# Self-attention with queries and keys projected transposed, rotated along the free axis, and scored in rows of 32

## The chip, the cores and the metric

The kernel runs on one core of one Trainium2 chip. Its engines are TensorE (PE; its weight loads are PEld), VectorE (DVE), ScalarE (ACT), GpSimd (POOL) and SyncE (SP, which here only issues DMAs). The metric is the device time of one execution in microseconds.

## The reference

One decoder layer on x of 4 x 1024 tokens with 256 channels: segmented self-attention, cross-attention on 77 context tokens, and a mixture of 8 experts with a shared one; after each, the result is added to x and layer-normalised. The change touches self-attention alone:

```python
x = seq * jax.lax.rsqrt(jnp.mean(seq * seq, axis=-1, keepdims=True) + RMS_EPS) * g
q, k, v = jnp.split(x @ w_qkv.T, 3, axis=-1)            # 16 heads of 64
q, k = (_rope(q), _rope(k))                             # t * cos + rot(t) * sin, pairs of channels
# 32 segments of 128 tokens; 16 memory keys and values go ahead of each segment's own
scores = jnp.einsum('bhid,bhjd->bhij', q, k) * scale    # masked: key <= query, or memory
out = jnp.einsum('bhij,bhjd->bhid', jax.nn.softmax(scores, axis=-1), v)
out = out.reshape(b * w, SEG, HEADS * DIM_HEAD) @ w_out.T
```

## The kernel before

The 4096 tokens are 32 segments of 128; four segments are a tile of 512. Self-attention works segment by segment, cross-attention and the router tile by tile, one tile behind, and the experts come last, from about 1060 us on. All engines walk through one list of steps, ATTENTION, and each takes from it what is its own, in order. `ORDER` (line 57) is the list for one segment s: a step is a letter and a number, and a capital means the segment before s. `mixed` (line 116) strews the steps of cross-attention evenly over four segments; in the first segments there are none yet.

The steps of one segment, with the lines in which they run:

- x: two transposes of x (L1100), split into a high and a low half of 16 bits (ACT L1339, DVE L1218).
- p0 to p5: projections in chunks of 512 columns, each six matmuls with 512 columns (L1110): two chunks of queries, two of keys, two of values. Tokens stand on the partitions. Since x is not normalised here, the rotation's table is scaled by each token's factor (step g, DVE L1199), and so are the values (ACT L1344).
- The rotation of p0 to p3: three products on DVE (L1230, L1232, L1233), their sum on POOL (L1044).
- r0 to r3: four transposes each, so that the channel stands on the partitions (L1116), copied out by ACT (L1353 for queries, L1349 for keys).
- s0 to s3: four heads each. Two causal masks of 288 columns start the sum (L1128), then products with 64 rows, one head in the upper and one in the lower half of the array (L1132). DVE takes the extremum of a row (L1238), ACT the exp of each head with its sum (L1361).
- n: one over the sums (DVE L1246) times the probabilities (POOL L1053, L1055). t: their transposes (L1139, ACT L1371). m: the transposes of the probabilities of the memory keys (L1143, ACT L1367).
- a: probabilities times values (L1153 for the memory, L1162), split by ACT (L1376) and DVE (L1251). y: the output projection, twelve matmuls with 256 columns each (L1171), added to x by DVE (L1260).

A product on TensorE takes a bank of a ring of eight, in the order of the list; a step waits until its banks are free. `a` also waits for all copies of `m` and of `v`. In cross-attention L656 and L673 are the last transposes and the router, L597 the queries, L609 the scores, L617 the transposes of probabilities (ACT L864), L629 their product, L859 the exp.

## Time and profile before

| | |
|---|---|
| median of 3 runs | 1518.81 us (1513.79 to 1522.55) |
| the profiled execution | 1529.66 us, span 1527.6 us |
| mean granted TensorE clock | 0.959 |
| busy: PE, DVE, ACT, POOL | 91%, 54%, 54%, 44% of the span |

The span is the time from the first to the last instruction of the profiled execution. In a timeline row, the first number is the start in us from the span's start and the second how long the merged instructions took; the shape is out<-in; the bracket is the engine's idle time before it and what released it. Matmuls overlap, so the length of a row of them reaches into the next; the distance between two starts tells what a group costs TensorE. In a lines row, count, busy us and mean ns of one are followed by the idle time before them.

### The profile page before, as it was taken

To read this page: it belongs to the slowest core of one execution; us is meant where nothing else is said; L and a number is where in the kernel's file an instruction comes from. 1 tells how busy PE (TensorE), PEld (TensorE's weight loads), DVE (VectorE), ACT (ScalarE), POOL (GpSimd) and SP (SyncE) were. 2 spreads that over 40 slices of the span, in tenths; PEclk is the share of its full clock that TensorE was granted. 3 is DMA by queue.
4 is the path that set the end of the run, shared out by engine and by line. 5 is a ranking of instruction groups with operands and counts; after the bars stand their busy time and mean duration, and the time that the engine had idled before them with its cause. 6 is when DMAs were issued, how large, how long until landed. Compare 5 with 4: busy or idle time off the path is not lost. (4 is left out here: it accounts for less than half of the span.)

```text
span 1527.6 us, 30199 instructions
## 1 busy us (share of the span) xinstructions
PE 1393.8 (91%) x10360; PEld 992.4 (65%) x10360; DVE 827.7 (54%) x2103; ACT 830.9 (54%) x2365; POOL 667.5 (44%) x744
## 2 busy tenths in 40 slices
PE   3899999999999999989989999998988899999965
PEld 1566677677767667755766776685566677776633
DVE  4555564665655566475635657543543544555354
ACT  4566665765566666645646656654534344445422
POOL 2455564554464455445435545432641350431172
PEclk9999999999999999979998999999999999999987
DMA  7081101101300210110011002004752452453241
GB/s 209 1 274 46 42 22 54 35 22 42 101 21 21 69 42 22 54 37 22 21 54 35 21 32 74 12 1 135 247 173 67 151 182 83 138 159 111 90 128 55
DMA packets 100639, 118.59 MB, mean 78 GB/s; under 512 B 17942, under 2 KB 88899, under 8 KB 100496
## 3 DMA queue, kind: packets, MB, share of 16 engines
q1 hardware_dynamic: 80480, 75.80, 15.7%
q10 hardware_dynamic: 13872, 24.09, 4.8%
q0 software_dynamic: 6144, 16.79, 3.5%
q8 instruction: 91, 1.49, 0.4%
q14 instruction: 52, 0.43, 0.1%
HBM read 64.61 MB, written 52.04 MB: 76 GB/s over the span
## 5 line engine op out<-in xcount | busy, mean ns | idle before, releaser
L1110 PE MATMUL ps_work<-w_qkv_split,x_transposed_split 128*128 128x512 f16 x1152 | 287.7, 391 | 14.9 <-DVE x_transposed_split L1218 8.9
L1361 ACT ACTIVATE probs<-ps_work,score_bias 128x144 f32<-128x144 f32 x512 | 187.8, 380 | 148.9 <-DVE score_bias L1238 148.9
L1044 POOL TENSOR_TENSOR roped<-rot_cos,rot_sin 128x512 f32<-128x512 f32 x128 | 165.7, 1295 | 143.5 <-DVE rot_sin L1233 143.4
L1053 POOL TENSOR_TENSOR probs<-probs,sum_reciprocal 128x512 f32<-128x512 f32 x128 | 137.7, 1076 | 139.0 <-DVE sum_reciprocal L1246 138.9
L1110 PEld LDWEIGHTS ps_work<-w_qkv_split,x_transposed_split 128*128 128x128 f16 x1152 | 110.3, 100 | 134.8 <-issue 34.9
L1230 DVE TENSOR_TENSOR rot_cos<-ps_work,rope_scaled 128x512 f32<-128x512 f32 x128 | 87.7, 685 | 84.9 <-PE ps_work L1110 72.0
L1238 DVE TENSOR_REDUCE score_bias<-ps_work 128x2 f32<-128x288 f32 x256 | 104.4, 449 | 52.9 <-PE ps_work L1132 52.1
L1542 POOL DMA_INDIRECT x_scores<-values_by_expert,pair_place x64 | 63.7, 996 | 144.9 <-DMA values_by_expert<-pairs_out 98.1
L1646 DVE SCALAR_TENSOR_TENSOR silu_gate<-ps_m,silu_gate 128x352 f32<-128x352 f32 (+2 forms) x102 | 57.3, 562 | 117.2 <-PE ps_m L1610 71.7
L541 POOL TENSOR_TENSOR x_scores<-x_scores,x_max 128x1232 f32<-128x1232 f32 x32 | 72.0, 2249 | 99.5 <-DVE x_max L726 99.4
L1361 ACT ACTIVATION_READ_ACCUMULATOR probs<-ps_work,score_bias 128x1 f32 x512 | 104.7, 204 | 0.0
L1371 ACT COPY probs_transposed<-ps_work 128x512 f32<-128x512 f32 x128 | 76.1, 595 | 45.0 <-PE ps_work L1139 42.3
L1629 PE MATMUL ps_m<-w_down_split,x_then_y 128*128 (+1 forms) x702 | 90.5, 274 | 9.8 <-DVE pairs_transposed_split L1679 9.1
L1132 PE MATMUL ps_work<-k_transposed,q_transposed 64*128 64x144 f32 x1024 | 98.8, 312 | 0.0
L1171 PE MATMUL ps_work<-w_out_split,ads_out_transposed_split 128*128 128x256 f16 x768 | 97.3, 278 | 0.0
L1171 PEld LDWEIGHTS ps_work<-w_out_split,ads_out_transposed_split 128*128 128x128 f16 x768 | 76.5, 100 | 24.6 <-issue 4.5
L1610 PE MATMUL ps_m<-w_gate_split,pairs_transposed_split 128*128 x468 | 85.6, 320 | 6.5 <-ACT pairs_out L1771 5.9
L1732 ACT ACTIVATE silu_gate<-ps_m 128x352 f32<-128x352 f32 (+2 forms) x102 | 50.3, 494 | 75.6 <-PE ps_m L1610 39.9
L1132 PEld LDWEIGHTS ps_work<-k_transposed,q_transposed 64*128 64x128 f32 x1024 | 71.0, 188 | 31.0 <-issue 31.0
L1529 POOL DMA_INDIRECT tokens_by_expert<-x_to_scatter,pair_place x64 | 63.5, 992 | 57.9 <-DVE tile_expert L822 31.1
L1067 POOL TENSOR_TENSOR expert_weights_split<-expert_weights,expert_weights_split 128x768 f16<-128x768 f32 x27 | 44.4, 1644 | 99.8 <-ACT expert_weights L1335 99.8
L1610 PE MATMUL ps_m<-w_up_split,pairs_transposed_split 128*128 x468 | 85.0, 319 | 1.4 <-DVE x_then_y L1688 1.4
(224 smaller groups left out, 2989.9 us busy)
## 6 DMA issues: line engine op xcount, KB each, us to landing
expert_split<-expert_weights_split ACTq DMA_DIRECT2D x27, 384.0 KB, 2.6
tokens_by_expert<-zero_rows SPq DMA_DIRECT2D x2, 4992.0 KB, 26.0
x_then_y<-tokens_by_expert SPq DMA_DIRECT2D x78, 128.0 KB
values_by_expert<-pairs_out SPq DMA_DIRECT2D x78, 128.0 KB
x_then_y<-in_x SPq DMA_DIRECT2D x8, 512.0 KB, 4.0
x_rows<-x_heads_then_x SPq DMA_DIRECT2D x8, 512.0 KB, 4.9
x_split_rows<-x_transposed_split SPq DMA_DIRECT2D x8, 512.0 KB, 2.8
acc<-x_rows SPq DMA_DIRECT2D x8, 512.0 KB, 5.3
```

The source lines that it names most:

```text
L541: pool.tensor_tensor(x, x, bcast(c.mx[:, t % 2, :].rearrange("p (g h) -> p g h", g=KD), 3, NCTX), ALU.subtract).then_inc(c.s_sub, 1)
L1044: pool.tensor_tensor(roped[:, k, :, :].rearrange("p h (s j) -> p s h j", s=2), rot_a[:, k % 2, :].rearrange("p (s h j) -> p s h j", s=2, h=8),
L1053: pool.tensor_tensor(prob[:, heads, 0:SEG], prob[:, heads, 0:SEG], bcast(rc[:, heads], 2, SEG), ALU.mult).then_inc(s_norm, 1)
L1110: ins = pe.matmul(at, xT[:, s % 2, zx, h, :], wqkv[:, zw, h, ch * 512:(ch + 1) * 512], start=(h == 0 and z == 0), stop=(h == KD - 1 and z ...
L1132: ins = pe.matmul(out[z][:, p * NK:(p + 1) * NK], qT[half, cur, 2 * k + p, :], kt[half, cur, 2 * k + p, :], start=False, stop=(p == 1))
L1171: ins = pe.matmul(at[:, 0:D], oT[:, zo, 4 * k + j, :], wo[:, zw, 4 * (j // 2) + 2 * k + j % 2, :], start=(j == 0 and z == 0), stop=(j == 3 ...
L1230: dve.tensor_tensor(rot_a[:, k % 2, :].rearrange("p (q j) -> p q j", q=16), at.rearrange("p (q j) -> p q j", q=16), bcast(cos, 1, 16), ALU ...
L1238: dve.tensor_reduce(nm[:, 4 * k:4 * k + 4].rearrange("p (h z) -> p z h", z=2)[:, z, :], c.slot(use + z)[:, 0:2 * NK].rearrange("p (h k) -> ...
L1361: ins = act.activation(prob[:, head, :], c.slot(use + z)[:, p * NK:(p + 1) * NK], ACT.Exp, bias=nm[:, head:head + 1], scale=-1.0, accum_ou ...
L1371: act.copy(pT[:, 4 * k:4 * k + 4, :], at.rearrange("p (h t) -> p h t", h=4)).then_inc(drained, 1)
L1610: ins = pe.matmul(ps_m[:, u % 4, 0:I], xq[:, q % 2, zx, k, :], w_e, start=(k == 0 and p == 0), stop=(k == KD - 1 and p == 2))
L1629: ins = pe.matmul(at[:, 0:D], hQ[0:m, q % 2, zh, n * P:(n + 1) * P], w_t, start=(n == 0 and p == 0), stop=(n == len(IT) - 1 and p == 2))
```

## The change

Queries and keys are projected with the weights as the resting operand and two segments of x as the moving one (step q, eight for a pair of segments, twelve matmuls with 256 columns each), so that the result has the channel on the partitions and the token along the free axis. For that x is normalised before its transposes (step u on ACT), and the table of angles is loaded once, in eight DMAs, transposed by TensorE (16 transposes, step c) and kept. The rotation becomes three SCALAR_TENSOR_TENSOR on DVE with a table that no longer depends on the segment, and POOL's sum goes straight into the queries and keys. Steps r, their transposes and copies are gone.

A head's 64 channels are now 32 first and 32 second components of its pairs, four heads beside each other on 128 partitions, each with 32 rows. A score is the sum of two products with 32 rows. Step s makes eight heads in four banks: four masks and 16 products (before: four heads in two banks, twice two). DVE and ACT take the first two banks in step s and the other two in step e.

There are two lists now, EVEN and ODD, for a segment's place in its pair: the projections of both segments of the next pair stand in ODD, x's transposes in EVEN. The memory keys come in 16 small DMAs instead of 4.

```diff
-BEFORE = "w0 x0 x1 g w1 p0 w2 p1 w3 p2 r0 w4 p3 r1 w5 p4 r2 p5 r3 wo x0 x1".split()
-ORDER = "g0 T2 s0 p0 n0 p1 T3 M1 s1 p2 r0 n1 A0 s2 t0 r1 p3 Y0 n2 t1 m0 s3 r2 p4 Y1 x0 n3 p5 x1 r3".split()
+
+
+
+
+
+
+
+
+BEFORE = "c0 c1 c2 c3 u0 u1 w0 x0 x1 x2 x3 w1 q0 q1 q2 w2 q3 w3 q4 w4 q5 q6 w5 q7 v0 v1 wo".split()
+EVEN = "s0 T2 e0 T3 M1 A0 n0 v0 n1 Y0 s1 v1 e1 Y1 u0 t0 n2 u1 t1 n3 m0 x0 x1 x2 x3".split()
+ODD = "s0 T2 e0 q0 T3 q1 M1 A0 n0 q2 n1 Y0 q3 s1 q4 e1 Y1 q5 v0 n2 t0 q6 n3 t1 q7 m0 v1".split()
...
+    for step in BEFORE if s < 0 else (EVEN, ODD)[s % 2]:
+        kind, k = step[0], step[1:]
+        if kind == "w":
+            yield ("w", len(CHUNKS) if k == "o" else int(k))
+            continue
+        k, pair = int(k), s // 2 + 1
+        if kind == "c":
+            yield ("c", 0, k)
+        elif kind in "ux":
+            n, k = (2 * pair + k, 0) if kind == "u" else (2 * pair + k // KD, k % KD)
+            if n < SEGS:
+                yield (kind, n, k)
+        elif kind == "q":
+            if 2 * pair < SEGS:
+                yield ("q", pair, k)
+        else:
+            n = s + 1 if kind == "v" else s - 1 if kind.isupper() else s
+            if 0 <= n < SEGS:
+                yield (kind.lower(), n, k)
...
-USES = {kind: 1 for kind in "x p r t m y ck cv cb tx cq cs ca cw to co t2 cr kp".split()}
-USES["a"] = USES["cs"] = USES["s"] = 2
+USES = {kind: 1 for kind in "c x q v t m y ck cv cb tx cq cs ca cw to co t2 cr kp".split()}
+USES["a"] = USES["cs"] = 2
+USES["s"] = 4
...
+        angles = sb("cos_sin_by_token", [P, 2, TB * TT])
+        xs = sb("x_normed", [P, 2, D])
+        xT = sb("x_transposed_split", [P, 2, 2, KD, 2 * SEG], F16)
...
-        roped = sb("roped", [P, 4, 8, DH])
-        qT = sb("q_transposed", [P, 2, H // 2, SEG])
-        kt = sb("k_transposed", [P, 2, H // 2, NK])
+        qT = sb("q_rotated", [P, 2, 2, H // 4, SEG])
+        kt = sb("k_rotated", [P, 2, 2, H // 4, NK])
...
+            for u in range(2):
+                for r in range(4):
+                    sp.dma_start(rope[:, :, u, r, :], dram["rope"][0:TB * TT, u, :].rearrange("(n p) j -> p n j", p=P)).then_inc(s_angles, 16)
...
+                if kind == "q":
+                    r, k = step[1:]
                     pool.wait_ge(*rw.done(USE[step]))
-                    pool.tensor_tensor(
-                        roped[:, k, :, :].rearrange("p h (s j) -> p s h j", s=2),
-                        rot_a[:, k % 2, :].rearrange("p (s h j) -> p s h j", s=2, h=8),
-                        rot_b[:, k % 2, :].rearrange("p (s h j) -> p s h j", s=2, h=8),
-                        ALU.add).then_inc(s_roped, 1)
+                    if r > 0:
+                        for e in range(4):
+                            pool.wait_ge(*rw.full(USE["s", 2 * r - 1, k // 4] + e))
+                    dst = (qT, kt)[k % 2][:, :, :, k // 2, 0:SEG]
+                    at = (8 * r + k) % 2
+                    pool.tensor_tensor(dst.rearrange("p b u t -> p u b t"),
+                                       rot_a[:, at, :].rearrange("p (u b t) -> p u b t", u=2, b=2),
+                                       rot_b[:, at, :].rearrange("p (u b t) -> p u b t", u=2, b=2), ALU.add).then_inc(s_roped, 1)
...
-                if kind == "p":
...
+                if kind == "q":
+                    r = s
                     if k == 0:
+                        for b in range(2):
+                            for h in range(KD):
+                                pe.wait_ge(*rw.done(USE["x", 2 * r + b, h]))
+                    if r == 0:
+                        pe.wait_ge(s_wlo, k // 4 * 2 + k % 2 + 1)
+                    first = (k % 2 * 2 + k // 4) * 512 + k // 2 % 2 * P
+                    for u in range(2):
+                        cols = slice(first + u * 256, first + u * 256 + P)
                         for h in range(KD):
-                            pe.wait_ge(*rw.done(USE["x", s, h]))
+                            for z, (zw, zx) in enumerate(PASSES):
+                                ins = pe.matmul(at[:, u * 256:(u + 1) * 256], wqkv[:, zw, h, cols], xT[:, r % 2, zx, h, :],
+                                                start=(u == 0 and h == 0 and z == 0), stop=(u == 1 and h == KD - 1 and z == 2))
...
-                if kind == "r":
-                    pe.wait_ge(s_roped, s * 4 + k + 2)
-                    for p in range(4):
-                        ins = pe.transpose(at[:, p * P:(p + 1) * P], roped[:, k, 2 * p:2 * p + 2, :], ident[:, :])
...
+                    pe.wait_ge(s_roped, s // 2 * 8 + 4 * k + 4)
+                    out = [c.slot(use + e) for e in range(4)]
+                    for e in range(4):
+                        pe.matmul(out[e][:, 0:2 * NK], identb[:, :], cmask[:, :, :], start=True, stop=False)
+                    for j in range(2):
+                        for u in range(2):
+                            for e in range(4):
+                                own = slice(32 * e, 32 * e + 32)
+                                ins = pe.matmul(out[e][:, j * NK:(j + 1) * NK], qT[own, cur, u, 2 * k + j, :],
+                                                kt[own, cur, u, 2 * k + j, :], start=False, stop=(j == 1 and u == 1))
+                                if j == 1 and u == 1:
+                                    ins.then_inc(rw.filled[(use + e) % c.slots], 1)
...
+                if kind == "q":
+                    r, k = step[1:]
+                    i = 8 * r + k
                     dve.wait_ge(*rw.full(use))
-
-                    dve.wait_ge(s_roped, n * 4 + max(k, 1))
-                    t = at.rearrange("p (s h j) -> p s h j", s=2, h=8)
-                    b = rot_b[:, k % 2, :].rearrange("p (s h j) -> p s h j", s=2, h=8)
-                    cos, sin, neg = (rope_r[:, n % 2, m, :] for m in range(3))
-                    dve.tensor_tensor(rot_a[:, k % 2, :].rearrange("p (q j) -> p q j", q=16),
-                                      at.rearrange("p (q j) -> p q j", q=16), bcast(cos, 1, 16), ALU.mult)
-                    dve.tensor_tensor(b[:, 0], t[:, 1], bcast(neg, 1, 8), ALU.mult)
-                    dve.tensor_tensor(b[:, 1], t[:, 0], bcast(sin, 1, 8), ALU.mult).then_inc(drained, 1)
-                if kind == "s":
+                    if i < 2:
+                        dve.wait_ge(*rw.done(USE["c", 0, TB * NB // 2 - 1]))
+                    else:
+                        dve.wait_ge(s_roped, i - 1)
+                    own = slice(2 * r % (TB * NB) * SEG, 2 * r % (TB * NB) * SEG + 2 * SEG)
+                    cos, sin = angles[:, 0, own], angles[:, 1, own]
+                    t, a, b = (at_.rearrange("p (u t) -> p u t", u=2) for at_ in (at, rot_a[:, i % 2, :], rot_b[:, i % 2, :]))
+                    scale = (-SCALE, 1.0)[k % 2]
+                    dve.scalar_tensor_tensor(out=a, in0=t, scalar=scale, in1=bcast(cos, 1, 2), op0=ALU.mult, op1=ALU.mult)
+                    dve.scalar_tensor_tensor(out=b[:, 0], in0=t[:, 1], scalar=-scale, in1=sin, op0=ALU.mult, op1=ALU.mult)
+                    dve.scalar_tensor_tensor(out=b[:, 1], in0=t[:, 0], scalar=scale, in1=sin, op0=ALU.mult, op1=ALU.mult
+                                             ).then_inc(drained, 1)
...
+                if kind == "u":
+                    n = step[1]
+                    T, b = divmod(n, NB)
+                    act.wait_ge(s_rms, 2 * T + 2)
+                    if n >= 2:
+                        act.wait_ge(*rw.full(USE["x", n - 2, KD - 1]))
+                    act.activation(xs[:, n % 2, :], c.xy[:, T % 3, b, :], ACT.Copy, scale=rstd[:, n:n + 1]).then_inc(s_xs, 1)
...
+                if kind in "se":
                     s, k = step[1:]
-                    for z in range(2):
-                        act.wait_ge(s_bias, (s * 4 + k) * 2 + z + 1)
-                        for p in range(2):
-                            head = 4 * k + 2 * p + z
-                            ins = act.activation(prob[:, head, :], c.slot(use + z)[:, p * NK:(p + 1) * NK], ACT.Exp,
-                                                 bias=nm[:, head:head + 1], scale=-1.0, accum_out=sums[:, head:head + 1])
-                        ins.then_inc(rw.drained[(use + z) % c.slots], 1)
+                    use = USE["s", s, k]
+                    for e in (0, 1) if kind == "s" else (2, 3):
+                        act.wait_ge(s_bias, (s * 2 + k) * 4 + e + 1)
+                        for j in range(2):
+                            own = 8 * k + 4 * (e // 2) + 2 * j + e % 2
+                            ins = act.activation(prob[:, own, :], c.slot(use + e)[:, j * NK:(j + 1) * NK], ACT.Exp,
+                                                 bias=nm[:, own:own + 1], scale=-1.0, accum_out=sums[:, own:own + 1])
+                        ins.then_inc(rw.drained[(use + e) % c.slots], 1)
```

TensorE's rows of segment 1 before, from its first scores to its output projections (the counts are products as written; those with f32 operands run as two instructions each):

```order
L1128 MATMUL ps_work<-causal_mask,identity_bf 128x288 x2
L1132 MATMUL ps_work<-k_transposed,q_transposed 128x144 x4
L1110 MATMUL ps_work<-w_qkv_split,x_transposed_split 128x512 x12
L1139 MATMUL ps_work<-identity,probs 128x128 x4
L1143 MATMUL ps_work<-identity,mem_probs 128x128
L1128 MATMUL ps_work<-causal_mask,identity_bf 128x288 x2
L1132 MATMUL ps_work<-k_transposed,q_transposed 128x144 x4
L1110 MATMUL ps_work<-w_qkv_split,x_transposed_split 128x512 x6
L1116 MATMUL ps_work<-identity,roped 128x128 x4
L1153 MATMUL ps_work<-mem_probs_transposed,mem_v_blocks 128x128 x8
L1162 MATMUL ps_work<-probs_transposed,values 64x128 x16
```

And of segment 2 now, an even one, from its scores to its first output projection:

```order
L1147 MATMUL ps_work<-causal_mask,identity_bf 128x288 x4
L1152 MATMUL ps_work<-k_rotated,q_rotated 128x144 x16
L1159 MATMUL ps_work<-identity,probs 128x128 x8
L1163 MATMUL ps_work<-identity,mem_probs 128x128
L1173 MATMUL ps_work<-mem_probs_transposed,mem_v_blocks 128x128 x8
L1182 MATMUL ps_work<-probs_transposed,values 64x128 x16
L1136 MATMUL ps_work<-w_qkv_split,x_transposed_split 128x512 x6
L1191 MATMUL ps_work<-w_out_split,heads_out_transposed_split 128x256 x12
```

Between L1143 and L1153 stood a group of scores, a projection and transposes of the queries; between L1163 and L1173 stands nothing.

ScalarE's rows of the same segment 2 now, from the exps of its first scores to the copies of heads (a):

```order
L1381 ACTIVATE probs,probs_sum<-ps_work,score_bias 128x144 x4
L1391 COPY probs_transposed<-ps_work 128x512
L1381 ACTIVATE probs,probs_sum<-ps_work,score_bias 128x144 x4
L1391 COPY probs_transposed<-ps_work 128x512
L1387 COPY mem_probs_transposed<-ps_work 128x128
L1396 ACTIVATE heads_out_transposed_split<-ps_work 128x512 x2
```

And before, in segment 1:

```order
L1361 ACTIVATE probs,probs_sum<-ps_work,score_bias 128x144 x4
L1371 COPY probs_transposed<-ps_work 128x512
L1367 COPY mem_probs_transposed<-ps_work 128x128
L1361 ACTIVATE probs,probs_sum<-ps_work,score_bias 128x144 x4
L1323 ACTIVATE x_squared,mean_square<-x_then_y 128x256
L1353 ACTIVATE q_transposed<-ps_work 128x512
L1376 ACTIVATE heads_out_transposed_split<-ps_work 128x512 x2
```

The memory copy, which `a` waits for, stood behind four exps and now stands behind eight and both copies of probabilities.

## Rows read from the trace of the kernel before

**Rows 1.** The page: span, and TensorE's busy time, share and count.

```profile
span 1527.6 us, 30199 instructions
...
PE 1393.8 (91%) x10360; PEld 992.4 (65%) x10360; DVE 827.7 (54%) x2103; ACT 830.9 (54%) x2365; POOL 667.5 (44%) x744
```

**Rows 2.** Windows, segment 3 and segments 12-15: length, busy by engine, PEclk, DMA.

```profile
105.90:128.30 22.40, 21.83 (x184) 15.23 (x185) 11.75 (x31) 14.80 (x50) 11.69 (x13) 1.00 0.53 174
377.70:508.90 131.20, 128.29 (x984) 91.43 (x985) 74.95 (x204) 80.64 (x246) 66.84 (x72) 0.97 0.15 48
```

**Rows 3.** TensorE's timeline, segment 12: start, us, engine, line, operation.

```profile
378.72 2.76 PE L1110 MATMUL ps_work<-w_qkv_split,x_transposed_split 128*128 128x512 f16 x12
...
381.76 0.27 PE L1143 MATMUL ps_work<-identity,mem_probs 128*128 128x128 f32 x1
...
385.66 1.16 PE L1153 MATMUL ps_work<-mem_probs_transposed,mem_v_blocks 64*128 64x128 f32 x16
```

**Rows 4.** ScalarE's timeline in the same stretch.

```profile
379.31 0.38 ACT L1361 ACTIVATE probs<-ps_work,score_bias 128x144 f32<-128x144 f32 x1 [1.01 <-DVE score_bias L1238]
...
380.75 2.07 ACT L354 ACTIVATE x_heads_then_x<-x_then_y,ln_shift,ln_rstd 128x256 f32<-128x256 f32 x4
382.72 0.57 ACT L1371 COPY probs_transposed<-ps_work 128x512 f32<-128x512 f32 x1
383.19 0.28 ACT L1367 COPY mem_probs_transposed<-ps_work 128x128 f32<-128x128 f32 x1
```

**Rows 5.** TensorE's timeline inside segment 9.

```profile
302.91 0.65 PE L1116 MATMUL ps_work<-identity,roped 128*128 128x128 f32 x4
303.40 1.46 PE L1110 MATMUL ps_work<-w_qkv_split,x_transposed_split 128*128 128x512 f16 x6
304.70 1.47 PE L1171 MATMUL ps_work<-w_out_split,ads_out_transposed_split 128*128 128x256 f16 x12
306.10 0.79 PE L609 MATMUL ps_work<-ctx_k_blocks,xq_transposed 64*128 64x308 f32 x4
...
310.95 0.42 PE L1128 MATMUL ps_work<-causal_mask,identity_bf 128*128 128x288 bf16 x2
311.30 0.76 PE L1132 MATMUL ps_work<-k_transposed,q_transposed 64*128 64x144 f32 x8
311.99 0.39 PE L1110 MATMUL ps_work<-w_qkv_split,x_transposed_split 128*128 128x512 f16 x1
```

**Rows 6.** Lines view of TensorE, 41.7 to 1042.6 us: count | busy, mean.

```profile
L1116 PE MATMUL ps_work<-identity,roped 128*128 128x128 f32 x496 | 77.3, 279 | 0.0
```

**Rows 7.** TensorE's timeline, product of probabilities and values, segment 10.

```profile
319.14 1.16 PE L1153 MATMUL ps_work<-mem_probs_transposed,mem_v_blocks 64*128 64x128 f32 x16
320.23 1.97 PE L1162 MATMUL ps_work<-probs_transposed,values 128*64 128x128 f32 x32
322.13 0.79 PE L609 MATMUL ps_work<-ctx_k_blocks,xq_transposed 64*128 64x308 f32 x4
```

**Rows 8.** Timeline of the start, ScalarE and VectorE.

```profile
13.40 1.32 ACT L1311 ACTIVATE w_qkv_split<-x_probs_transposed,rms_gain_scaled 128x512 f16<-128x512 f32 x2
...
41.17 0.23 DVE L1214 TENSOR_SCALAR causal_mask<-causal_mask 128x288 bf16<-128x288 bf16 x1
```

**Rows 9.** Lines view of VectorE, 41.7 to 1042.6 us.

```profile
L1230 DVE TENSOR_TENSOR rot_cos<-ps_work,rope_scaled 128x512 f32<-128x512 f32 x124 | 84.9, 685 | 83.3 <-PE ps_work L1110 72.0 <-issue 11.2
...
L1251 DVE SCALAR_TENSOR_TENSOR ads_out_transposed_split<-ps_work,ads_out_transposed_split 128x512 f16<-128x512 f32 x62 | 42.2, 690 | 59.2 <-ACT ads_out_transposed_split L1376 59.0
```

**Rows 10.** Lines view of ScalarE, the same stretch.

```profile
L864 ACT COPY x_probs_transposed<-ps_work 128x512 f32<-128x512 f32 (+1 forms) x84 | 44.6, 538 | 14.3 <-PE ps_work L617 12.5 <-issue 1.8
...
L859 ACT ACTIVATE x_scores<-x_scores 128x1232 f32<-128x1232 f32 x28 | 35.1, 1254 | 2.4 <-POOL x_scores L541 2.4
```

**Rows 11.** A long wait in TensorE's timeline.

```profile
668.95 0.80 PE L664 MATMUL ps_work<-chosen_either,rank_lower 128*128 128x128 f32 x2 [5.94 <-DVE chosen_before L796]
```

**Rows 12.** The window around it, PEclk third from the end.

```profile
665.30:675.60 10.30, 6.65 (x27) 4.17 (x28) 6.87 (x29) 2.15 (x9) 1.29 (x2) 0.50 0.24 78
```

More of the change, by code:

```diff
@@ L133, in attention_steps @@
     work = [("load", 0), ("ss", 0, 0), ("ss", 0, 1), ("ss", 0, 2), ("ss", 0, 3)]
[L134 to L135 removed]
+    work += [("sr", 0)] + list(segment_steps(-1))
     own = []
```

148 lines of the change are left out of this document (51 added, 97 removed).

## The prediction

> **What bounds the kernel now.** I read the page's shares first, then the windows view, then the timeline of TensorE and of ScalarE inside one tile. TensorE (PE) is busy 91% of a span of 1527.6 us [rows 1]. In the tile of segments 12 to 15 it is busy 128.3 of 131.2 us, and in segment 3, which has no cross-attention work mixed in, 21.8 of 22.4 us; ScalarE (ACT) stands at 80.6 and 14.8 there [rows 2]. So between the first scores (41.7 us) and the last (about 1043 us) the length is TensorE's own work plus some 3 us of waits a tile. That TensorE hardly waits is a property of the order: the short transpose of the memory probabilities (L1143) starts at 381.76 and the product that needs its copy (L1153) only at 385.66, with scores, a projection and two transpose groups between [rows 3]. ScalarE makes that copy at 383.19 [rows 4], so it is early by 2 us.
>
> **TensorE work, term by term** (stage after the first scores, 31 segments unless said).
> 1. Transposes of queries and keys go: one group of four runs from 302.91 to 303.40, 0.49 us [rows 5], 0.44 where no tiled product stands ahead of it; I take 0.46. 496 of them stand after the first scores [rows 6], 124 groups: -57 us.
> 2. Projections of queries and keys: a chunk for one segment was six matmuls with 512 columns, 303.40 to 304.70, 1.30 us; a new one for two segments is twelve with 256, half as many chunks. The output projection is twelve with 256 columns: 304.70 to 306.10, 1.40 us [rows 5]. The price of a new step against two old half-steps is thus 0 to +0.10 us, over 120 steps 0 to +12; I take +4. All of segment 1's are now made before the first scores: -5.
> 3. Scores. Four heads cost two masks (310.95 to 311.30, 0.35) and eight instructions in 64-row tiles (311.30 to 311.99, 0.69) [rows 5]: 1.04, or 4.16 a segment. Two tiles work side by side: sixteen instructions take 1.09 us (L1153) and thirty-two 1.90 (L1162) [rows 7], so a round of two costs about 0.12 and the rest, 0.2, is going into the tiled form and out. Now eight heads take four masks (0.59) and 32 instructions. If four row groups of 32 share a round, these are 8 rounds, 0.2 + 8 x 0.12 = 1.17, together 1.77, twice a segment: 3.54, so -0.62 x 32 = -20 us. If only two at a time share one, 16 rounds, 2.1 + 0.59 = 2.7: +40 us. The low end is 8 rounds at 0.10 (128 columns instead of 144, no more than that is in reach): -30. I take -20: both tiled forms in rows 7 keep every tile of the array at work, whichever way it is cut in two.
> 4. The start. The first scores wait for the mask, whose last touch ends at 41.4 [rows 8]; ScalarE splits the first weights at 13.40 [rows 8]. Ahead of that now stand four copies of the angles (0.6 each) and two normalisations (0.4 each), +3.2, and VectorE has eight rotations of 1.3 us instead of four before it reaches the mask, +5; some of both lies in waits it has there today. 0 to +12, I take +5. The table of angles comes in eight DMAs of 1,024 pieces of 128 bytes, on SP's queue ahead of the small weights and beside the weight loads on ACT's; TensorE can transpose nothing of x until they have landed. This is what the upper end holds.
>
> Sum of TensorE's terms: -57 + 4 - 5 - 20 + 5 = -73 us.
>
> VectorE's rotation turns from TENSOR_TENSOR (685 ns on 512 elements) into SCALAR_TENSOR_TENSOR, which takes 690 on the same size from PSUM [rows 9]: nothing. It loses the scaling of the table. GpSimd writes the sum straight into q and k, same size: nothing, in either direction under 30 us of an engine that is not the bound. ScalarE loses four copies a segment of 0.6 and gains one of 0.4: -64 us of its time, none of it on the path today. TensorE hides all of these; that cover goes in part, as follows.
>
> **The wait that is added.** In the new order the product of probabilities and values (L1173, "A") stands right behind the transpose of the memory probabilities, and in an even segment nothing but transposes lies between the scores and it; in an odd one only two projections. A waits for ScalarE's copy, and ScalarE is in order: four exps of the scores, copy, four more exps, copy, memory copy. The chain from a segment's first mask: scores 1.8; exps begin 0.6 after the scores end (378.72 to 379.31) and four take 1.44 (379.31 to 380.75) [rows 3, 4]; copy 0.6, exps 1.45, copy 0.6, memory copy 0.3 [rows 4]: A can start at 6.8. TensorE has until then 1.8 + 0.44 + 0.44 + 0.11 = 2.8 in an even segment and 5.5 with two projections in an odd one. Wait: 4.0 and 1.3 us.
> With cross-attention mixed in, both sides get more. By the four segments of a tile: the one with the last transposes and router has ScalarE +2.4 (four operations) and +1 (two DMA issues), A at 10.2, TensorE 5.5: 4.7. The next has ScalarE's normalisation of four blocks (2.07 [rows 4]) and the issues, A at 9.9, TensorE 5.5: 4.4. The third has two copies of 0.6 and the issues, A at 9.0, TensorE 3.7: 5.3. The fourth has the exp of 1.25, three copies of 0.54 [rows 10] and the issues, A at 10.6; TensorE has a product of 20 matmuls (2.4) and three transpose groups, 9.0: 1.6. Sum 16. Near the end of even segments x's transposes wait for the normalised x, which ScalarE makes behind both halves of the second scores (2 us), and in the third segment a cross-attention product waits for copies held up there (3 us): 5 more, 21 a tile. A wait taken early makes the next one shorter, and the hand sum has every copy at full length, so I take 18, less the 3 to 4 of today: +14 in each of seven tiles, +98. The first segments without cross-attention: two pairs with 7 against 1: +10. Bounds: 0 (the mixing hides it, as today) and +150 (21 a tile, nothing given back).
> These waits also cost clock. Ahead of L664 TensorE waited 5.94 us [rows 11], and from 665.30 to 675.60 its granted clock was 0.50, the lower of its two levels [rows 12]; half of the 10 us is lost. Twenty waits of 4 us could each cost 3 to 5, but much of it falls into stretches where ScalarE is waited for anyway: 0 to +75, I take +15, near the low end, since in the tile in rows 2 the clock stayed at 0.97 with its shorter waits.
>
> **Sum.** -73 + 98 + 10 + 15 = +50. The profiled execution took 1529.7 us (span 1527.6, 2 around it) and would take 1580; it lies 0.7% above the median of the runs, 1518.8. On the median I forecast 1569 us.
>
> A rule that speaks against the change: rows 7 show sixteen instructions of two tiles in 1.09 us, almost exactly two at once. The Trainium skill, TensorE: Matmul & The Clock Gate, section on the measured speedup against the span model, gives 3.07 times for four row tiles, not 4. By it, an estimate, the rounds of term 3 would be 1.3 times as long and the term about -1 instead of -20; no row here has four row tiles.
>
> **Rivals.**
> - Faster: the waits at A stay short. The place is A in each segment; the mechanism is that the cross-attention steps, and ScalarE's 64 us less work, let it run up to A before TensorE is there. For it: ScalarE is idle 50 us of the tile in rows 2. Against: it is not lack of capacity but a chain of 6.8 us with 2.8 us of cover. It decides from about 2.3 us of added wait a segment (73 / 32); with 35 us in all and no clock lost the time is 1518.8 - 73 + 35 = 1481 us.
> - Slower than forecast: row groups of 32 share a round only in pairs. Term 3 becomes +40, 60 more, part of it waits' cover: 1569 + 50 = 1619 us. For it: nothing here runs four. Against: both ways of cutting in two run side by side in full [rows 7].
> - No change: half the waits, 73 against 73: 1519.
> - That transposes remain is no rival: the order has no row of L1116 left.
>
> **How the numbers follow.** The forecast has 0.50 (its own range 1535 to 1610), the faster rival 0.28, the pairs 0.12, no change 0.07, and 0.03 for a clock lost at every wait (1640 and over). Two runs of this kernel tell about 0.5% apart, so faster than that has 0.28, within it 0.07, slower 0.65. The lower end 1472 takes in the faster rival with its own spread, and leaves out the full -73 with no wait at all (1446); the upper end 1640 takes in the pairs.
>
> **What would show it.** Right: TensorE's busy time falls by 60 to 80 us while its idle time between first and last scores rises past 120, most of it ahead of L1173, released by ScalarE's L1387; ScalarE's exps no longer wait most for VectorE; granted clock in the attention stage under 0.95. 32 score instructions and four masks take 1.8 us, 2.7 if the pairs are right. Wrong: idle ahead of L1173 under 50 us, or a tile of segments under 125 us. First scores before 42 or after 53 us would make term 4 wrong.

## The result, and the profile after

The changed kernel takes 1625.5 us (median of four runs, 1624.1 to 1629.1) where the kernel before took 1520.7 (1513.8 to 1523.3) on the same chip: 1.070 times, 95% interval 1.067 to 1.072. I forecast 1569, inside a range of 1472 to 1640. So it is slower, as forecast, but by 105 us instead of 50.

The page after, its span and the busy time of the engines (before: [rows 1]):

```profile
span 1624.0 us, 32749 instructions
...
PE 1386.9 (85%) x11656; PEld 1062.2 (65%) x11656; DVE 802.8 (49%) x2071; ACT 776.7 (48%) x2273; POOL 664.4 (41%) x744
```

TensorE is busy 7 us less in a span that is 96 us longer. ScalarE's work has shrunk by 54 us and is on the way all the same. The windows view: length, busy time of PE, PEld, DVE, ACT and POOL, then the granted clock (third from the end). Here is the stretch from the first scores to 20 us behind the start of the last segment's (the "stage" below). For the kernel before:

```profile
41.70:1042.60 1000.90, 958.21 (x7401) 682.44 (x7401) 570.25 (x1508) 612.42 (x1890) 496.92 (x547) 0.97 0.14 46
```

And after, followed by the tile of segments 12 to 15 (before: [rows 2]):

```profile
58.70:1136.60 1077.90, 940.59 (x8598) 739.99 (x8599) 539.24 (x1459) 551.74 (x1779) 484.65 (x538) 0.91 0.12 40
425.30:568.70 143.40, 126.28 (x1146) 101.47 (x1145) 73.70 (x201) 74.78 (x235) 66.47 (x73) 0.92 0.13 43
```

The tile has grown from 131.2 us [rows 2] to 143.4, and TensorE is busy 2 us less in it. To take the stage apart, I split TensorE's busy time by the granted clock of each stretch: half of what ran at the lower level (1.2 GHz) is lost, the rest is work at full clock. "Idle" is length less busy time. This table holds for every kernel below too; the loss is close to busy time times (1 − granted clock).

| kernel | first scores at | stage | work at full clock | idle | lost at half clock | median of the runs |
|---|---|---|---|---|---|---|
| before | 41.7 | 1000.9 | 929.0 | 42.7 | 29.2 | 1520.7 |
| after | 58.7 | 1077.9 | 856.8 | 137.3 | 83.8 | 1625.5 |
| b1_late_copy | 41.5 | 1154.7 | 925.9 | 159.8 | 69.0 | 1685.9 |
| a1_cover | 58.5 | 1053.6 | 853.1 | 128.7 | 71.8 | 1604.6 |
| a2_start | 49.0 | 1076.3 | 858.0 | 142.5 | 75.8 | 1618.9 |
| a3_fill | 60.6 | 1046.7 | 943.4 | 77.0 | 26.3 | 1596.3 |
| a9_copies_first | 60.6 | 1012.0 | 857.5 | 97.9 | 56.6 | 1552.9 |
| a4_order | 60.9 | 994.1 | 854.1 | 91.8 | 48.3 | 1536.0 |
| a5_order_start | 43.6 | 994.2 | 854.1 | 91.8 | 48.3 | 1526.4 |
| a7_early_n | 44.3 | 962.8 | 852.3 | 72.9 | 37.6 | 1486.5 |
| a8_fill_best | 43.4 | 950.0 | 898.7 | 37.6 | 13.7 | 1474.7 |

The change, stage by stage: start +17.0, work −72.2, idle +94.6, half clock +54.6, behind the stage +2.4: +96.4, the difference of the two spans.

The lines view of TensorE in the stage of the kernel after, for the groups with long waits ahead of them (count | busy, mean ns | idle before, and who ended it):

```profile
L630 PE MATMUL ps_work<-ctx_v_blocks,x_probs_transposed 128*128 128x136 f32 x560 | 80.0, 304 | 21.1 <-ACT x_probs_transposed L865 16.2 <-ACT probs L1381 4.9
...
L1173 PE MATMUL ps_work<-mem_probs_transposed,mem_v_blocks 64*128 64x128 f32 x496 | 45.4, 333 | 35.9 <-ACT mem_probs_transposed L1387 35.8
L610 PE MATMUL ps_work<-ctx_k_blocks,xq_transposed 64*128 64x308 f32 x224 | 45.2, 480 | 9.2 <-ACT probs L1381 9.2
...
L657 PE MATMUL ps_work<-identity,x_heads_then_x 128*128 128x128 f32 x54 | 13.3, 339 | 15.3 <-ACT x_heads_then_x L355 11.9 <-ACT probs_transposed L1391 2.9
L1107 PE MATMUL ps_work<-identity,x_normed 128*128 128x128 f32 x60 | 13.1, 307 | 14.6 <-ACT x_normed L1368 14.6
```

A (L1173) holds a quarter of the idle time. It waits 3 to 4.6 us in seven of 32 segments and 0.6 in most others. Most of the rest stands ahead of products of the cross-attention and of x's transposes. The releaser in all of these rows is ScalarE: over the stage, the waits that it ended rose from 26.5 us before to 113.6. In segment 2, TensorE and ScalarE (start, us, engine, line, operation):

```profile
100.18 0.65 PE L1147 MATMUL ps_work<-causal_mask,identity_bf 128*128 128x288 bf16 x4
...
100.77 1.26 PE L1152 MATMUL ps_work<-k_rotated,q_rotated 32*128 32x144 f32 x32
101.96 1.09 PE L1159 MATMUL ps_work<-identity,probs 128*128 128x128 f32 x8
...
102.89 0.27 PE L1163 MATMUL ps_work<-identity,mem_probs 128*128 128x128 f32 x1
...
103.98 0.59 ACT L1391 COPY probs_transposed<-ps_work 128x512 f32<-128x512 f32 x1
...
105.88 0.63 ACT L1391 COPY probs_transposed<-ps_work 128x512 f32<-128x512 f32 x1
106.35 0.34 ACT L1387 COPY mem_probs_transposed<-ps_work 128x128 f32<-128x128 f32 x1
106.94 2.08 PE L1173 MATMUL ps_work<-mem_probs_transposed,mem_v_blocks 64*128 64x128 f32 x16 [3.77 <-ACT mem_probs_transposed L1387]
```

The transpose of the memory probabilities is ready at 103.16. Its copy starts at 106.35, because eight exps and two larger copies stand ahead of it in ScalarE's queue. This is the chain of the forecast: A at 6.8 us from the segment's first mask (100.18), here 6.76. The windows behind the wait show its second price:

```profile
100.20:106.90 6.70, 2.96 (x46) 2.29 (x44) 1.69 (x5) 4.74 (x20) 2.23 (x3) 0.87 0.00 0
106.90:115.00 8.10, 8.06 (x67) 6.86 (x68) 1.53 (x4) 1.79 (x3) 1.06 (x2) 0.68 0.01 2
```

The granted clock falls during the wait and is 0.68 over the next 8 us, in which TensorE hardly stands still: another 2.6 us lost to a wait of 3.8. Behind each of the seven waits of 3 us or more ahead of A, the mean granted clock of the next 8 us is between 0.60 and 0.80. (A's sixteen instructions take 2.08 us here, 1.16 at full clock [rows 7].)

The start. The angles' DMAs on SP's queue, the first transposes, the last work ahead of the mask's sign on VectorE, and the first masks:

```profile
2.60 16.32 SPq L990 DMA_DIRECT2D probs_transposed<-in_rope x8
...
21.89 1.51 PE L1112 MATMUL ps_work<-identity,probs_transposed 128*128 128x128 f32 x6 [21.89 <-DMA probs_transposed<-in_rope]
...
56.03 2.29 DVE L1223 SCALAR_TENSOR_TENSOR w_out_split<-x_scores,w_out_split 128x2048 f16<-128x2048 f32 x1 [2.80 <-ACT w_out_split L1332]
58.24 0.23 DVE L1226 TENSOR_SCALAR causal_mask<-causal_mask 128x288 bf16<-128x288 bf16 x1
...
58.72 1.11 PE L1147 MATMUL ps_work<-causal_mask,identity_bf 128*128 128x288 bf16 x4 [5.15 <-DVE causal_mask L1226]
```

Eight DMAs keep SP's sequencer 16.3 us; the last of them lands at 21.8 us, and TensorE's list begins with their transposes, so its first instruction starts at 21.9 us, where the kernel before had its first at 7.25. ScalarE's first weight split moves from 13.4 [rows 8] to 26.9 us. SP's next loads, which wait for the last piece of the weights, go out at 20.6 us instead of 16.6. The slices are unequal: the first takes 0.51 us, the last two 5.65 and 3.69. In these windows from 2.6 us on, the DMA engines' share is the second number from the end. After:

```profile
2.60:10.00 7.40, 0.00 (x0) 0.00 (x0) 0.17 (x1) 0.00 (x0) 0.00 (x0) 1.00 1.05 219
10.00:19.00 9.00, 0.00 (x0) 0.00 (x0) 0.00 (x0) 3.32 (x9) 1.27 (x2) 1.00 1.09 319
```

The share was 0.74 and 0.72 in the same windows of the kernel before. My reading is that the DMA engines are full and the queue is held back behind them; no run here separates that from another reason. The Trainium skill, Perfetto Trace Analysis, "What DMA-bound means", reads such solid slices on the issuing engine as the making of descriptors. By that alone eight DMAs of one kind should take alike, and the last two took 11 and 7 times as long as the first. Its advice, larger descriptors, is part of what a2_start below tries.

### The profile page after: what moved, and what is told of

It is laid out like the page before. It is cut to its first block and busy times, and to the rows that moved or that the text cites. A ratio compares the mean times of both kernels' runs of the same rounds, so it can differ in the third digit from the quotient of the medians.

```text
span 1624.0 us, 32749 instructions
## 1 busy us (share of the span) xinstructions
PE 1386.9 (85%) x11656; PEld 1062.2 (65%) x11656; DVE 802.8 (49%) x2071; ACT 776.7 (48%) x2273; POOL 664.4 (41%) x744
## 5 line engine op out<-in xcount | busy, mean ns | idle before, releaser
L1127 PE MATMUL ps_work<-x_transposed_split,w_qkv_split 128*128 128x256 f16 x1536 | 197.0, 281 | 12.1 <-ACT probs L1381 4.7
L1127 PEld LDWEIGHTS ps_work<-x_transposed_split,w_qkv_split 128*128 128x128 f16 x1536 | 152.1, 101 | 43.9 <-issue 15.0
L1052 POOL TENSOR_TENSOR q_rotated<-rot_cos,rot_sin 128x512 f32<-128x512 f32 x64 | 82.6, 1291 | 151.6 <-DVE rot_sin L1247 151.0
L1245 DVE SCALAR_TENSOR_TENSOR rot_cos<-ps_work,cos_sin_by_token 128x512 f32<-128x512 f32 x128 | 88.0, 688 | 98.9 <-PE ps_work L1127 97.3
L1268 DVE SCALAR_TENSOR_TENSOR ads_out_transposed_split<-ps_work,ads_out_transposed_split 128x512 f16<-128x512 f32 x64 | 44.3, 692 | 184.6 <-ACT ads_out_transposed_split L1396 184.6
L1052 POOL TENSOR_TENSOR k_rotated<-rot_cos,rot_sin 128x512 f32<-128x512 f32 x64 | 82.0, 1281 | 43.1 <-DVE rot_sin L1247 42.9
L630 PE MATMUL ps_work<-ctx_v_blocks,x_probs_transposed 128*128 128x136 f32 x560 | 80.0, 304 | 21.1 <-ACT x_probs_transposed L865 16.2
L1136 PE MATMUL ps_work<-w_qkv_split,x_transposed_split 128*128 128x512 f16 x384 | 96.5, 389 | 1.4 <-DVE w_qkv_split L1219 1.4
L630 PEld LDWEIGHTS ps_work<-ctx_v_blocks,x_probs_transposed 128*128 128x128 f32 x560 | 75.4, 210 | 26.4 <-issue 24.2
L1152 PE MATMUL ps_work<-k_rotated,q_rotated 32*128 32x144 f32 x2048 | 88.1, 312 | 0.0
```

The costliest lines, as they stand in the source:

```text
L630: ins = pe.matmul(at[:, g * OG:(g + 1) * OG], c.pT[:, t % 2, g * NCH + ch, :], c.vbd[:, g, ch, :], start=(ch == 0), stop=(ch == NCH - 1))
L1052: pool.tensor_tensor(dst.rearrange("p b u t -> p u b t"), rot_a[:, at, :].rearrange("p (u b t) -> p u b t", u=2, b=2), rot_b[:, at, :].rea ...
L1127: ins = pe.matmul(at[:, u * 256:(u + 1) * 256], wqkv[:, zw, h, cols], xT[:, r % 2, zx, h, :], start=(u == 0 and h == 0 and z == 0), stop=( ...
L1136: ins = pe.matmul(at, xT[:, s // 2 % 2, zx, h, own], wqkv[:, zw, h, (4 + k) * 512:(5 + k) * 512], start=(h == 0 and z == 0), stop=(h == KD ...
L1152: ins = pe.matmul(out[e][:, j * NK:(j + 1) * NK], qT[own, cur, u, 2 * k + j, :], kt[own, cur, u, 2 * k + j, :], start=False, stop=(j == 1 ...
```

## Experiments

**Only the order, on the old products (b1_late_copy).** In the kernel before, the product A follows its copy at once:

```diff
-ORDER = "g0 T2 s0 p0 n0 p1 T3 M1 s1 p2 r0 n1 A0 s2 t0 r1 p3 Y0 ..."
+ORDER = "g0 s0 T2 s1 T3 M1 A0 p0 n0 p1 p2 r0 n1 s2 t0 r1 p3 Y0 ..."
```

> The kernel before, with one change: the mem-prob transposes' copy (M1) stands directly ahead of the value products A in each segment's list, behind both halves' scores, as in the changed kernel. All of TensorE's work is that of before. Theory 'waits' (the changed kernel loses by waits for ScalarE's chain of exponentials and copies, and by the half clock that follows them): 2 to 4 us of wait per segment ahead of A in most of 32 segments, 40 to 110 us more in all, so 1560 to 1630 us. Rival 'other work covers it' (A's place in the list costs nothing, the changed kernel's loss lies in its new products): within 10 us of the kernel before.

Measured: 1685.9 us, 1.108 times before (1.105 to 1.111), past the upper end of what I expected. What ended the waits ahead of its A (L1153), in us and times:

```profile
  ACT mem_probs_transposed L1367: 96.6, 32
```

The window over its stage:

```profile
41.50:1196.20 1154.70, 994.95 (x7348) 712.52 (x7348) 569.58 (x1500) 605.53 (x1865) 489.16 (x542) 0.93 0.12 39
```

All 32 segments wait for that copy, 3.0 us each, where the kernel before waits 1.1 us in all. So the place in the list alone costs more than the whole change, on unchanged products. The new products aren't needed to explain the waits. The list also moves the second scores forward, and 23 us of waits for the copies of k stand ahead of their masks, so not all of the 165 us belongs to A.

**Work between the copy and A (a1_cover).** Two q products in odd segments, the second scores in even ones. The edit moves copies too: in even segments T2 and T3 stand ahead of the scores, in odd ones T2:

```diff
-EVEN = "s0 T2 e0 T3 M1 A0 n0 v0 n1 Y0 s1 v1 e1 Y1 u0 t0 n2 u1 t1 n3 m0 x0 x1 x2 x3"
+EVEN = "T2 T3 s0 M1 e0 s1 e1 A0 n0 v0 n1 v1 Y0 u0 t0 n2 Y1 u1 t1 n3 m0 x0 x1 x2 x3"
-ODD = "s0 T2 e0 q0 T3 q1 M1 A0 n0 q2 ..."
+ODD = "T2 s0 T3 e0 M1 q0 q1 A0 n0 q2 ..."
```

> The changed kernel with other orders within a segment: in odd segments two q products (2.6 us of TensorE) stand between the mem-prob transpose and A, in even ones the second half's scores (1.8 us) do. Nothing is computed otherwise. Theory 'waits': the 36 us of idle time ahead of A fall under 8, and half-clock time with them; attention stage 40 to 80 us shorter, whole kernel 1545 to 1585 us. Rival 'the wait only moves' (ScalarE's chain as a whole is late, so the next product that needs it waits instead): idle time of the stage stays at 125 to 145 us and the time within 15 us of 1625.

Measured: 1604.6 us (1.055, 1.053 to 1.057). The waits ahead of A fall from 36 to 13 us, but idle time of the stage only from 137 to 129: 50 us now stand ahead of the masks (L1147; 11 in the changed kernel). Most of them end with ScalarE's exps, which free the banks of the first scores:

```profile
  ACT probs L1381: 34.6, 14
```

The time lies between the two expectations (up to 1585, from 1610), the idle time on the rival's side. Filling the gap in front of one product helps little when the filler itself waits for the same queue.

**Copies ahead of the exponentials, and nothing else (a9_copies_first).**

```diff
-EVEN = "s0 T2 e0 T3 M1 A0 n0 v0 ..."
+EVEN = "T2 T3 M1 s0 e0 A0 n0 v0 ..."
-ODD = "s0 T2 e0 q0 T3 q1 M1 A0 n0 q2 ..."
+ODD = "T2 T3 M1 s0 e0 q0 q1 A0 n0 q2 ..."
```

> The changed kernel with one move only: the last two prob transposes, the mem-prob transpose and with them their three copies stand ahead of the segment's scores and exponentials in both lists; in the odd list the first two q products stay between scores and A. Everything else in the lists is as in the changed kernel. If it is the place of these copies in ScalarE's queue that makes A wait, the 36 us ahead of A fall under 8, little comes back elsewhere, and the time falls by 35 to 65 us, to 1560 to 1590. If most of what a4_order gained came of its other moves (second scores right behind A, q products spread, x transposes between prob transposes), the time stays above 1600.

Measured: 1552.9 us (1.022, 1.020 to 1.024), 73 us less than the changed kernel by moving three steps, and 7 us below the range of 1560 to 1590 that I expected. Segment 2 again:

```profile
101.40 0.27 PE L1163 MATMUL ps_work<-identity,mem_probs 128*128 128x128 f32 x1
101.50 0.65 PE L1147 MATMUL ps_work<-causal_mask,identity_bf 128*128 128x288 bf16 x4
...
102.08 0.27 ACT L1387 COPY mem_probs_transposed<-ps_work 128x128 f32<-128x128 f32 x1
102.09 1.26 PE L1152 MATMUL ps_work<-k_rotated,q_rotated 32*128 32x144 f32 x32
103.28 1.16 PE L1173 MATMUL ps_work<-mem_probs_transposed,mem_v_blocks 64*128 64x128 f32 x16
```

The window from the masks on:

```profile
101.50:109.50 8.00, 7.50 (x104) 5.71 (x102) 2.99 (x8) 5.27 (x21) 1.45 (x2) 1.00 0.01 2
```

The copy now follows its transpose by 0.7 us instead of 3.5, A waits for nothing, and the clock stays at 1.00. In the whole execution A waits for its copy once, 1.0 us. The scores (1.8 us) now stand between the transpose and A as well, but the copy ends 0.7 us behind the transpose (102.35 against 101.67), so in this segment the queue and not this cover took the wait away. Three groups of the cross-attention wait less with it: L630 from 21.1 to 9.2, L610 from 9.2 to 4.8, L674 from 11.7 to 1.4. Idle time falls by 39 us, the loss at half clock by 27. Not everything went away, however. The transposes L657 and L1107, which wait for what ScalarE normalises, keep their 30 us (now 33). The prob transposes (L1159), of which two now stand at the segment's start, wait for GpSimd's normalising (1.5 us ahead of them in the changed kernel), so part of the waits did come back elsewhere:

```profile
L1159 PE MATMUL ps_work<-identity,probs 128*128 128x128 f32 x504 | 83.8, 296 | 21.3 <-POOL probs L1059 20.4 <-ACT probs L1381 0.7
```

**The clock apart from the waits (a3_fill).** Dummy products into a bank that the waiting step owns already:

```diff
+                if step in FILL:
+                    pe.wait_ge(*rw.free(USE[step]))
+                    for n in range(FILL[step]):
+                        pe.matmul(c.slot(USE[step])[:, 0:2 * NK], identb[:, :], cmask[:, :, :], start=True, stop=True)
```

> The changed kernel, with dummy products (identity by mask, 288 columns, 0.12 us each at full clock, into the bank that the step is about to fill) ahead of the 45 steps before which TensorE stood still for 0.9 us or more, for about 0.8 of each gap. The chain that TensorE waits for isn't made shorter. Theory 'the half clock comes of the waits': granted clock of the stage rises from about 0.92 to 0.96 or more, half-clock time falls from 187 us to under 90, and the time by 30 to 50 us to 1575 to 1595. Rival 'the half clock belongs to the new products' (narrow row groups, or work of some other kind): half-clock time stays above 160 us and the time between 1615 and 1640.

Measured: 1596.3 us (1.049, 1.046 to 1.051), 29 us less, though TensorE does some 87 us more of work in the stage:

```profile
60.60:1107.30 1046.70, 969.69 (x9255) 757.53 (x9256) 539.10 (x1459) 550.30 (x1779) 484.08 (x538) 0.97 0.13 42
```

The granted clock of the stage goes from 0.91 to 0.97, back to that of before, with the new products as they are; the time just missed the 1595 that I had as the upper end. Half-clock loss falls from 83.8 to 26.3. So this loss follows TensorE's pauses and not the narrow row groups. The fillers are no pure gain, since a filler that outlasts its gap delays the step: −60 of idle time, −57 of half clock and +87 of work is −31.

**The start alone (a2_start).** Four changes at once: one DMA for the table, replication on GpSimd, the small loads earlier, and x's transposes ahead of those of the angles:

```diff
-            for u in range(2):
-                for r in range(4):
-                    sp.dma_start(rope[:, :, u, r, :], dram["rope"][0:TB * TT, u, :].rearrange("(n p) j -> p n j", p=P)).then_inc(s_angles, 16)
-            sp.wait_ge(s_wq[len(CHUNKS) - 1], 16)
+            sp.dma_start(rows_in, dram["rope"][0:TB * TT, :, :].rearrange("(n p) c j -> p n c j", p=P)).then_inc(s_angles, 16)
+            sp.wait_ge(s_wq[2], 16)
...
+            pool.wait_ge(s_angles, 16)
+            for u in range(2):
+                pool.tensor_copy(rope[:, :, u, :, :], bcast(rows_in[:, :, u, :], 2, 4)).then_inc(s_fan, 1)
-BEFORE = "c0 c1 c2 c3 u0 u1 w0 x0 x1 x2 x3 w1 q0 ..."
+BEFORE = "u0 u1 w0 x0 x1 x2 x3 c0 c1 c2 c3 w1 q0 ..."
```

> The changed kernel, with the angles loaded by one DMA of 384-byte pieces and laid out in fours by two GpSimd copies, x's transposes ahead of those of the angles, and the small loads begun once the third of the six weight pieces is there. Theory 'the eight angle loads hold SyncE's queue for 16.3 us': first scores at 44 to 50 us where the changed kernel has 58.7, the rest as it was, so 1611 to 1617 us. Rival 'the start is set by the weights' own loads and splits': first scores stay after 54 us and the time above 1620.

Measured: 1618.9 us (1.063, 1.059 to 1.067). The issue of the table and the first masks:

```profile
2.60 0.51 SPq L990 DMA_DIRECT2D probs<-in_rope  x1
...
48.95 1.12 PE L1150 MATMUL ps_work<-causal_mask,identity_bf 128*128 128x288 bf16 x4 [5.16 <-DVE causal_mask L1229]
```

First scores at 49.0 instead of 58.7, as the theory had it; which of the four changes brought how much is not shown. The median fell by 6.6 us only, 2 us above the expected range, in runs that spread over 10 us (1611 to 1621). The last 5.2 us are a wait for the mask's sign, which VectorE turns behind eight rotations and all weight splits; the last of these, of w_out, it starts after 3.0 us of waiting for ScalarE's half. The window from 10 to 19 us speaks against full DMA engines as the whole reason for the long slices:

```profile
10.00:19.00 9.00, 3.12 (x15) 3.05 (x16) 1.61 (x4) 6.89 (x19) 2.18 (x3) 1.00 1.10 339
```

The share is 1.10 here too, and of the eight DMAs that SP issues in it seven take 0.34 to 0.66 us and one 1.81. They are other DMAs, however, so the reason stays open.

**A fuller order (a4_order), and with it the start (a5_order_start).** Copies first as in a9_copies_first; in a5 the mask's sign is turned behind the third weight chunk.

```diff
+EVEN = "T2 T3 M1 s0 e0 A0 n0 v0 s1 n1 e1 Y0 v1 u0 Y1 t0 n2 u1 x0 t1 x1 n3 m0 x2 x3"
+ODD = "T2 T3 M1 s0 e0 q0 A0 n0 s1 n1 e1 q1 Y0 q2 v0 Y1 q3 t0 n2 q4 t1 q5 n3 q6 m0 v1 q7"
```

> The changed kernel with another order within a segment: the last two prob transposes, the mem-prob transpose and their copies first, ahead of the scores, so that ScalarE makes the three copies that A needs before it begins the segment's exponentials; the second half's scores right behind A; q products, v products and x transposes spread between the prob transposes. Nothing is computed otherwise. Theory 'ScalarE's queue' (A and the transposes wait because a copy stands behind exponentials in ScalarE's queue): the stage's idle time falls from 137 us to 70 or less and half-clock time from 187 us to under 110; whole kernel 1530 to 1575 us. Rival 'the chain itself is too long' (score, minimum, exponential, reciprocal, normalising, transpose, copy: whatever the order, some product waits for it): idle time stays above 110 us and the time above 1590.

> The order of a4_order and the start of a2_start together, with the mask's sign turned on VectorE behind the third weight chunk in place of behind w_out, and the mask loaded on a semaphore of its own. If the two causes are independent, the time is that of a4_order less 10 to 14 us (first scores at 45 to 48 us in place of 58.7). If the first segments were waiting for something else behind the start, less than 6 us.

Measured: a4_order 1536.0 us (1.012, 1.009 to 1.014), a5_order_start 1526.4 (1.007, 1.004 to 1.009). The time is where the theory on ScalarE's queue had it. Idle time, at 91.8 us, missed its "70 or less", and half-clock time, 113.5, its 110 by little. The stage is now 7 us shorter than that of the kernel before; what is left of the slowdown is the start. a5_order_start takes its first scores back to 43.6 us with the same stage:

```profile
43.60:1037.80 994.20, 902.38 (x8614) 712.40 (x8612) 539.58 (x1462) 558.69 (x1796) 488.35 (x542) 0.94 0.13 43
```

That is 17.3 us earlier, but 9.7 in the medians, just under the expected 10 to 14. a4_order's profiled run was the slowest of its four, 7 us over their median, so the spans (1541.3 and 1519.9) overstate the difference.

**The remaining waits (a7_early_n).** Reciprocals and normalising earlier, both u steps together, more filler between a cross-attention norm and its reader:

```diff
+EVEN = "T2 T3 M1 s0 e0 A0 n0 v0 s1 n1 e1 Y0 v1 u0 n2 u1 Y1 n3 t0 x0 t1 x1 m0 x2 x3"
+ODD = "T2 T3 M1 s0 e0 q0 A0 n0 s1 n1 e1 q1 Y0 q2 v0 n2 Y1 q3 n3 t0 q4 t1 q5 q6 m0 v1 q7"
-                steps = steps[:9] + [("sr", T + 1)] + steps[9:]
+                steps = steps[:3] + [("sr", T + 1)] + steps[3:]
-... n2n . . . . t20 . t21 . . cr ...
+... n2n . . . . . . . t20 . t21 . . . cr ...
```

> a5_order_start with the second half's reciprocals and normalising (n2, n3) two to five places earlier in both lists, the two u steps (normed x) ahead of the second y product, the next tile's reciprocal root at place 3 in place of 9, and three to four more steps of self-attention set between a cross-attention tile's second norm and the products that read it. Theory 'each remaining wait is a consumer placed too near its producer': the 32.7 us of idle time ahead of the prob transposes and the 18.5 us ahead of the second transposes of the cross-attention fall to a third, the stage gains 25 to 45 us with the clock, whole kernel 1485 to 1505 us, faster than the kernel before. Rival 'GpSimd and VectorE are in the way wherever the steps stand' (queues full): the gaps move to other lines and the time is within 8 us of 1526.

Measured: 1486.5 us, 0.977 times before (0.974 to 0.981). This version beats both kernels.

```profile
44.30:1007.10 962.80, 889.92 (x8645) 707.85 (x8645) 544.65 (x1465) 557.00 (x1802) 492.64 (x545) 0.95 0.14 45
```

The waits ahead of the prob transposes fell from 32.7 to 11.8 us, those ahead of L657 from 18.5 to 1.9. So most of these were consumers placed too near. But the stage's idle time fell only by 19 us, half of that: the waits that VectorE ended rose from 13 to 35 us, those ahead of the masks from 2 to 13. The rival on queues thus holds in part. Of the eight waits of 2 us or more that stay, six are for VectorE, among them 9.7 us ahead of L665 (5.9 before [rows 11]).

**Fillers on top (a8_fill_best).** The edit of a3_fill, at the 30 longest waits of a7_early_n.

> a7_early_n with dummy products ahead of its 30 longest waits (0.7 us and more), for 0.8 of each gap. Theory 'the half clock comes of the waits', as in a3_fill, where about 1 us of half-clock loss came back for each us filled: here some 43 us are filled, so half-clock loss falls by 15 to 35 us and the time by as much, 1453 to 1473 us. If what is left at half clock comes of many short gaps and not of these, the time is within 7 us of 1486.

Measured: 1474.7 us, 0.971 times before (0.969 to 0.973), and 12 less than a7_early_n, 2 us above the 1453 to 1473 that I expected. Half-clock loss fell by 24 us, idle time by 35, and the fillers took 46.

```profile
43.40:993.40 950.00, 912.39 (x9016) 722.75 (x9016) 544.41 (x1465) 556.25 (x1802) 492.73 (x545) 0.98 0.14 47
```

## Why the prediction was right and wrong

- **TensorE's work: the sum right, the sign for it not.** Terms 1 to 3 gave −78 us for the stage, measured −72.2 at full clock. I had written the sign as busy time, 60 to 80 us less, and that fell only by 17.6 in the stage (958.2 to 940.6), since what runs at the lower level is busy twice as long. The group of 32 score instructions takes 1.19 us (100.77 to 101.96, above) against 1.17 in term 3, so four row groups share a round and the rival with pairs fell. Rounds of four are 123 ns apart, as the rounds of two (L1132) are in the kernel before. (Rows 7, at 128 columns, fit 0.10 us a round and 0.28 for the rest better than my 0.12 and 0.2; at 144 columns the sum hardly differs.) By the 3.07 times of the Trainium skill's TensorE: Matmul & The Clock Gate, an estimate, the group would have taken 0.2 + 8 x 0.12 x 1.3 = 1.45 us; the measurement decides, at 144 columns, for four at once. (Term 3 by that figure comes to −2.5 us by my own working, not −1.)
- **The added wait: the sum nearly right, its place wrong.** +98 +10 forecast, +94.6 measured. The chain I worked out is in the trace to within 0.1 us in segment 2 (A at 6.76 us from the first mask), and the releaser is the one I named. But "most of it ahead of L1173" was wrong: 36 of 137, under the 50 that I had given as a sign of being wrong. About three quarters of my sum (16 of 21 us a tile) stood at A, some 80 us; measured were 35 there and 60 elsewhere. That the sum came near is in part luck. With cross-attention mixed in, its steps mostly stand between the scores and the memory transpose, not between the transpose and A. TensorE waits there, for the same ScalarE (3.8 us ahead of L657 and L674 in segment 12), and when it reaches the transpose, ScalarE has caught up and A waits 0.55 us for the copy alone. My sum had counted those steps as cover and given them only 5 us of waits a tile. Of the added idle time, 87 us are waits that ScalarE ended, and moving three copies ahead of the exponentials takes 56 of them away (a9_copies_first). So the cause, ScalarE's in-order queue, is the forecast one; I had put its victims at one line.
- **The clock term failed: +15 forecast, +54.6 measured.** I took a value near the low end of 0 to +75 because a tile with short waits had kept 0.97. But I forecast waits of 4 us, and one such wait (above) took 2.6 us from the 8 behind it. The term should have been priced with the waits, not with the tile that had hardly any. b1_late_copy lost 40 us of clock for 117 of added idle time, the change 55 for 95, a3_fill got back 57 for 60 filled: 0.3 to 1 us for each us of waiting, and I had allowed 0.14.
- **Term 4, the start, failed: +5 forecast (0 to +12), +17.0 measured**, with the first scores at 58.7 us, past the 53 that I had named as its sign. I named the eight DMAs of small pieces as what the upper end holds, but gave them no price: the last lands at 21.8 us, and TensorE's first instruction comes 14.6 us later than before. With the table in one DMA, x's transposes first, the small loads and the mask's sign earlier (a5_order_start), the first scores come at 43.6, 1.9 us later than before. How the 17 us divide among these is not shown.
- These two missed terms are +39.6 and +12 us; the rest of the difference between +50 and +96.4 (span to span) is the work (+5.8), the tail (+2.4) and the waits (−13.4). The medians differ by 8 us more than the profiled spans, as the profiled run of the kernel before was 9 us over its median.
- **The rival "faster" fell** by its own measure: it needed under 2.3 us of added wait a segment, and there were 94.6 / 32 = 3.0, and with the clock 4.7. Its room was real, though: the same products in an order that suits them and with the start of a5_order_start reach 1486 us, near its 1481.

One more sign failed without weight for the time: ScalarE's exps still wait most for VectorE (198 us up to the end of the stage, 149 before).

So the change's gain in TensorE's work (72 us) is there and stays in every variant. It was paid back twice over by the order it came with, in waits (94.6) and clock (54.6), and by the start (17.0).

## What to carry to other kernels

When a step moves next to its producer, work out where the producer stands in its own engine's queue; a short copy behind eight exponentials is a long one. Then look at every other reader of that queue: they wait too. Moving a cheap producer ahead of a long batch on the busy queue (three steps, −73 us) did more than work put between it and its reader (−21, with some copies moved as well). Charge every wait of a few us on TensorE with a part of its length again for the clock, and price a DMA of small pieces by when the last of them lands and what stands behind that landing in each engine's list.

## What was not expected of the hardware

- Eight DMAs of 1,024 pieces of 128 bytes, beside the weights' loads, held SP's queue 16.3 us, each from 0.51 to 5.65 us. One DMA with 1,024 pieces of 384 bytes held it 0.51 us, as did the first of the eight.
- Waits of 3 to 4 us, not only longer ones, were followed by 8 us with a mean granted clock of 0.60 to 0.80, and 87 us of dummy products gave a net gain of 29 us. In a kernel that is in order otherwise (a7_early_n) 46 us of them still gave 12.
- Four row groups of 32 ran at the pace of two of 64: at 144 columns the rounds are 123 ns apart in both kernels.
